# Attention and a gate/up/down network on one core: x of two batches turned by DMA instead of TensorE, and the order around the first weight tiles

## The chip, the cores and the metric

One core of one Trainium2 chip runs the whole kernel. Its engines are TensorE (PE, matrix products), VectorE (DVE), ScalarE (ACT), GpSimd (POOL) and SyncE (SP, which here issues every DMA). The metric is device time in microseconds, the median of several executions. One execution was also profiled; every row below is from it, and times in rows count from the start of its span. PE, DVE, ACT, POOL and SP are the names in the rows; PEld is TensorE's loading of weights, which runs beside its products.

## The reference

x is 4 batches of 512 tokens with 1024 features. With xn = layernorm(x) over the features, the result is x + attention(xn) + network(xn):

```
qkv  = xn @ Wqkv + bqkv                  # 1024 -> 3 x 256, one head
attn = softmax(q k^T / 16) v @ Wo + bo
gate, up = (xn / 128) @ w_gate^T, (xn / 128) @ w_up^T        # 2752 inner columns
inter = trunc(clip(silu(gate) * up * 128, -128, 127))        # int8
net  = trunc(clip((inter @ w_down^T) * 128, -128, 127))      # int8
```

The truncations need gate and up nearly at fp32 precision, so products are made of fp16 parts.

## The kernel before

**Parts.** Every fp32 operand is split into a high fp16 part and a low one, the remainder. A product of two split operands is high x high, high x low and low x high. The gate/up weights lie on a grid that one fp16 part usually holds; each weight tile has a flag (`has_lo`) that says whether its low part is zero, and TensorE reads it into a register and skips the low products. TensorE cannot pass that point of a tile before the flag is there.

**First stage: attention, batch by batch.** x of a batch arrives as four tiles of 128 tokens (`x_at[0..3]`). VectorE takes statistics, ScalarE the root (`std_devs`), VectorE normalises in place (`normalise`). TensorE transposes each tile in eight 128x128 blocks (`transposes`, fp32, into PSUM), ScalarE copies it to the high part (`x_high`), VectorE subtracts for the low part (`x_low`); `xn` then holds x by features. `batch(b)` mixes the transposes of batch b + 1 with the `scores` of batch b, then runs `queries_keys(b + 1)` (96 products of 512 columns), `transpose_probs(b)`, `values(b + 1)` (96 products of 256 columns) and `attend(b)`. ScalarE moves queries and keys out of PSUM (`copy_qk`, two instructions for each of four blocks), and TensorE starts `values(b + 1)` only when the last of them is done (`qk_ok`). SP loads batch b + 1 when the transposes of batch b are done (`xt_ready`).

**Meanwhile GpSimd** makes sums of tokens over the finished `xn` for a scheme that saves a product in eight (`token_sums`, `second_sums`, `more_token_sums`, and at the end `other_sum`, four slices shared with VectorE), and reduces maxima over the partitions.

**Second stage: gate and up.** The 2752 columns are a half tile and 21 tiles of 128. The half tile comes first: four `half_job`s on TensorE, one a batch, with `transpose_probs(3)` and `attend(3)` between them. For each, ScalarE takes silu and a copy, VectorE multiplies and quantises. Then tiles 1 to 21 run as `gate_up(n)`: two `unit`s of six products (`gate_0`, `up_1_second` of the unit before, `up_1_first`, `gate_1_first`, `up_0` of the unit before, `gate_1_second`), 8 or 16 matmuls each, which VectorE and ScalarE turn into `inter` behind them. VectorE and ScalarE also prepare tile n + 1 within tile n: maximum, scales, high part, `off_grid`, four sums of weights, `gu_error`, and the sums from which the flag is made. The maxima of the half tile and of tiles 1 and 2 are taken early, from copies of the weights that wait in the second half of `tx` (`early_half_max`, `early_tile_max(0)`, `early_tile_max(1)`). For the half tile and tile 1 TensorE turns the sums into a row (`low_rows`) and VectorE reduces it (`low_flags`); from tile 2 on GpSimd reduces them (`low_parts`).

**Third stage: down**, eight tiles of 128 output features. The change does not touch it.

The order on each engine is written out by hand; each engine runs its own list and waits on counting semaphores. TensorE ahead of tile 1:

```
for c in range(B):
    if c >= 2:
        pe.wait_ge(inter_ok, c - 1)
    half_job(ps[:, 2 + c % 2, :], c % 2, c).then_inc(gu_ready, 1)
    if c == 1:
        transpose_probs(B - 1)
    if c == 2:
        attend(B - 1)
        low_rows(1, 1, 1)
```

VectorE quantises half job 2, then runs `attn_low(B - 1)` and `low_flags(1, 1, 1)`.

Of the kernel before, what the change touches and what calls it, by code (L numbers as in the profile page):

```python
# [47 lines left out]
def build(nc, eye, x_tok, x_feat, w_qkv, b_qk, b_v, w_gu, w_gu_last, w_down, w_o, b_o, spill, out):  # L48
# [24 lines left out]
    with ExitStack() as ctx:  # L73
# [97 lines left out]

        early_half = sums1.bitcast(F32)[:, 0:GU]
# [62 lines left out]
        early_in_ok = sem("early_in_ok")  # L235
# [59 lines left out]

        T_STEPS = 16 * HK
        MADE_FIRST = T_STEPS + 2 * HK
        T1_STEPS = MADE_FIRST + 22 * HK
        T3_DVE = HK // 2
# [5 lines left out]
        def _(sp):  # L305
# [19 lines left out]
            with sp.Fori(2, B) as b:  # L325

                sp.wait_ge(xt_ready, b * TT)
                load_x(b)

            sp.wait_ge(xt_ready, B * TT)  # L330
# [97 lines left out]
        def _(pool):  # L428
# [62 lines left out]
            def second_sums(k):  # L491

                for i, half in ((2, 0), (1, 1)):
# [59 lines left out]
            pool.wait_ge(xhi_ok, 3 * TT)  # L553
            pool.wait_ge(xlo_ok, 3 * TT)
            for k in range(HK):
                second_sums(k)
            pool.wait_ge(xhi_ok, B * TT)
            pool.wait_ge(xlo_ok, B * TT)
# [6 lines left out]
            low_parts(2, 0)  # L565
            for n in range(3, IT + HT):
# [5 lines left out]
        def _(pe):  # L572
# [40 lines left out]
            def queries_keys(b):  # L613

                pe.wait_ge(xhi_ok, b * TT + TT)
                pe.wait_ge(xlo_ok, b * TT + TT)
                for f in range(2 * DT):
# [66 lines left out]
            def batch(b, flags=False):  # L684


                transposes(b + 1, [0])

                pe.wait_ge(v_ok, b * TT + TT)
                transposes(b + 1, [1])  # L690

                pe.wait_ge(qk_lo_ok, b * 4 + 4)
                scores(b, range(0, 2))
                transposes(b + 1, range(2, TT))

                pe.wait_ge(v_lo_ok, b + 1)
                scores(b, range(2, TT))
                queries_keys(b + 1)
# [20 lines left out]
            with pe.Fori(0, B - 2) as b:  # L719
# [8 lines left out]
            def down_parts_made(h):  # L728

                pe.wait_ge(wlo_ok, 3 * h + (2 * (QKV + IT) + 3))  # L730
                pe.wait_ge(has_lo_ok, h + (IT - 1))
# [22 lines left out]
            for c in range(B):  # L754
                if c >= 2:
                    pe.wait_ge(inter_ok, c - 1)
# [21 lines left out]
            def multiply(bank, w, x, start=False, flag=None, between=None):  # L778

                for k in range(HK):  # L780
                    for part in range(2):
                        if flag is not None and k == HK - 1 and part == 0:
                            if isinstance(flag, int) and flag == 1:
                                pe.wait_ge(early_lo_ok, 2)
                            else:
                                pe.wait_ge(has_lo_ok, flag - 1)
# [1208 lines left out]
```

## Time and profile before

| | us |
|---|---|
| median of 3 runs (945.48 to 946.88) | 946.4 |
| profiled execution, whole | 945.15 |
| its span, first to last instruction | 943.4 |
| TensorE busy / VectorE / ScalarE / GpSimd | 921.6 / 790.8 / 580.5 / 178.4 |
| attention of batch 0, 1, 2 ends (TensorE) | 102.1, 150.0, 197.8 |
| last `half_job` ends | 224.1 |
| first product of tile 2 starts | 251.8 |

The times of single instructions overlap where an engine is pipelined: 12 matmuls in a row of a chain show the pitch, single rows of the timeline show each one's whole length. Idle time of an engine that nobody waits for costs nothing.

### The profile page before, as it was taken

How to read it: one execution, taken by the hardware profiler on the slowest of the kernel's cores; microseconds unless marked ns; L12 is line 12 of the kernel's file. 1: busy time of each engine (PE TensorE's matmuls, PEld its weight loads, DVE VectorE, ACT ScalarE, POOL GpSimd, SP SyncE). 2: the span in 40 equal slices, each digit the busy share in tenths (PEclk: the TensorE clock that was granted, in tenths of full speed). 3: DMA queues.
4: the chain of work that ended last, by engine and by line, in shares of the span. 5: the costliest groups of instructions: out<-in, count | busy, mean ns of one | idle time of the engine just before them, and what ended most of it. 6: DMA issues, size and time to landing. Idle time of an engine off the chain costs nothing.

```text
span 943.4 us, 13812 instructions
## 1 busy us (share of the span) xinstructions
PE 921.6 (98%) x4532; PEld 446.5 (47%) x4532; DVE 790.8 (84%) x1457; ACT 580.5 (62%) x852; POOL 178.4 (19%) x236
## 2 busy tenths in 40 slices
PE   7999999998999999999999999999999999999997
PEld 6566565653444444444444444444444343444443
DVE  7888596577988888888888888888888878998975
ACT  5553434646677766666666666677767555566651
POOL 0008999999000000000000000000000000000000
PEclk8999999998999999999999999999999999999999
DMA  7420200102011111111111111111123774444421
GB/s 269 164 90 1 90 0 22 46 1 90 14 66 64 65 68 67 67 67 67 67 67 67 67 67 67 67 67 67 67 87 114 321 292 157 157 156 156 156 100 45
DMA packets 18745, 87.79 MB, mean 93 GB/s; under 512 B 2320, under 2 KB 3600, under 8 KB 12688
## 3 DMA queue, kind: packets, MB, share of 16 engines
q1 hardware_dynamic: 18704, 87.24, 25.2%
q8 instruction: 26, 0.43, 0.2%
q14 instruction: 15, 0.12, 0.0%
HBM read 67.84 MB, written 18.35 MB: 91 GB/s over the span
## 4 chain that ended last, share of the span: by engine, by line
PE 86%; DVE 7%; DMA 3%; ACT 2%; issue 1%; SPq 0%; ACTq 0%; DVEq 0%
PE ps L789 52%; PE ps L980 12%; PE ps L941 4%; PE ps L619 2%; PE ps L623 2%; PE ps L621 2%; DMA tx<-x_feat 2%; PE ps L667 2%; PE ps L646 2%; PE ps L632 1%; PE ps L634 1%; PE ps L636 1%; PE ps L589 1%; PE ps L600 1%; PE ps L604 1%
## 5 line engine op out<-in xcount | busy, mean ns | idle before, releaser
L789 PE MATMUL ps<-xn,gu_s 128*128 128x512 f16 x672 | 158.8, 379 | 0.2 <-DVE work L1372 0.2
L789 PE MATMUL ps<-xn,gu_w 128*128 128x512 f16 x672 | 152.8, 380 | 4.7 <-DVE has_lo L1121 3.6
L789 PE MATMUL ps<-tx,gu_s 128*128 128x512 f16 x672 | 154.1, 383 | 0.1
L789 PEld LDWEIGHTS ps<-xn,gu_w 128*128 128x128 f16 x672 | 65.8, 98 | 85.1 <-DVE has_lo L1121 4.1
L789 PEld LDWEIGHTS ps<-tx,gu_s 128*128 128x128 f16 x672 | 66.2, 99 | 81.1 <-issue 2.9
L789 PEld LDWEIGHTS ps<-xn,gu_s 128*128 128x128 f16 x672 | 65.7, 98 | 79.5 <-DVE work L1372 0.7
L1360 DVE SCALAR_TENSOR_TENSOR work<-work 128x512 f16<-128x512 f32 (+1 forms) x120 | 84.7, 706 | 4.2
L789 PE MATMUL ps<-tx,gu_w 128*128 128x512 f16 x336 | 79.4, 379 | 0.7 <-DVE work L1378 0.7
L439 POOL PARTITION_ALL_REDUCE has_lo<-lo_sum x28 | 10.5, 374 | 353.7 <-ACT gu_w L1693 253.6
L1353 DVE TENSOR_SCALAR work<-work 128x512 f32<-128x512 f32 (+1 forms) x120 | 51.8, 432 | 26.7 <-ACT work L1763 26.6
L1763 ACT ACTIVATE work<-work 128x512 f32<-128x512 f32 (+1 forms) x88 | 55.0, 625 | 31.0 <-DVE work L1384 21.2
L431 POOL PARTITION_ALL_REDUCE gmax<-wmax x30 | 10.8, 360 | 326.0 <-DVE wmax L1052 239.3
L1816 ACT ACTIVATE work<-ps 128x512 f32<-128x512 f32 x42 | 24.6, 587 | 75.6 <-PE ps L789 75.6
L1693 ACT ACTIVATE gu_w<-gu_in,to_unit_n 128x1024 f16<-128x1024 f32 x42 | 48.2, 1148 | 23.6 <-DVE gu_in L1162 23.5
L980 PE MATMUL ps<-xn,tx 128*128 128x512 f16 x256 | 60.5, 379 | 0.0
L980 PE MATMUL ps<-xn,gu_in 128*128 128x512 f16 x256 | 59.7, 379 | 0.2 <-DMA xn<-spill 0.2
L1688 ACT ACTIVATE gu_w<-gu_in,minor,to_unit 128x1024 f16<-128x1024 f32 x42 | 51.8, 1235 | 10.8 <-DVE to_unit_n L1075 10.8
L1356 DVE TENSOR_SCALAR work<-work 128x512 f32<-128x512 f32 (+1 forms) x120 | 53.6, 447 | 4.1
L1766 ACT ACTIVATE work<-work 128x512 f16<-128x512 f32 (+1 forms) x88 | 54.1, 615 | 0.0
L1162 DVE SCALAR_TENSOR_TENSOR gu_in<-gu_w,unit,gu_in 128x1024 f32<-128x1024 f16 x42 | 52.3, 1287 | 0.0
L789 PEld LDWEIGHTS ps<-tx,gu_w 128*128 128x128 f16 x336 | 32.8, 98 | 40.6 <-DVE work L1378 1.2
L1699 ACT ACTIVATE gu_w<-gu_in,to_unit_n 128x1024 f16<-128x1024 f32 x42 | 47.7, 1137 | 0.0
(225 smaller groups left out, 1763.9 us busy)
## 6 DMA issues: line engine op xcount, KB each, us to landing
gu_in<-w_gu SPq DMA_DIRECT2D x21, 1024.0 KB, 4.8
spare<-w_down SPq DMA_DIRECT2D x7, 1408.0 KB, 7.0
spill<-act_q SPq DMA_DIRECT2D x19, 512.0 KB, 2.6
xn<-spill SPq DMA_DIRECT2D x4, 2048.0 KB, 11.7
tx<-x_feat SPq DMA_DIRECT2D x8, 1024.0 KB, 5.7
gu_in<-x_tok SPq DMA_DIRECT2D x8, 512.0 KB, 3.8
gu_w<-x_tok SPq DMA_DIRECT2D x8, 512.0 KB, 6.3
out<-tx SPq DMA_DIRECT2D x16, 256.0 KB, 2.8
```

The source lines that it names most:

```text
L789: mm = nc.tensor.matmul(ps[:, bank, :], w[k], x[k][part], start=(start and k == 0 and part == 0), stop=(k == HK - 1 and part == 1), skip_g ...
L941: mm = nc.tensor.matmul(ps[:, 2 * c + 1, :], wo_parts[par][:, w_lo, d * P:(d + 1) * P], attn_t[:, a_lo, d, c * CH:(c + 1) * CH], start=(d ...
L980: mm = nc.tensor.matmul(ps[:, 2 * c, :], dn_hi[par][:, n - 1, :], q, start=(opens and i == 0), stop=(closes and i == len(order) - 1))
L1162: nc.vector.scalar_tensor_tensor(gu_in[:, g, :], flat_hi(par, g), unit[:, par, g:g + 1], gu_in[:, g, :], ALU.mult, ALU.subtract).then_inc( ...
L1353: nc.vector.tensor_scalar(rnd[r], mag[r, buf, :], HALVES_UP, HALVES, ALU.add, ALU.max).then_inc(rnd_ok, 1)
L1356: nc.vector.tensor_scalar(tmp[r], rnd[r], HALVES_DOWN, ONES, ALU.subtract, ALU.add).then_inc(floor_ok, 1)
L1360: nc.vector.scalar_tensor_tensor(sgn[r, buf, :], tmp[r], ONES_DOWN, sgn[r, buf, :], ALU.subtract, ALU.mult).then_inc(signed_ok, 1)
L1688: nc.scalar.activation(flat(gu_hi[:, par, g, :, :]), gu_in[:, g, :], ACT.Identity, bias=grid[:, 0:1], scale=to_unit[:, par, g:g + 1]).then ...
L1693: nc.scalar.activation(flat(gu_lo[:, par, g, :, :]), gu_in[:, g, :], ACT.Abs, scale=to_unit_n[:, par, g:g + 1], accum_out=lo_sum[:, par, g ...
L1699: nc.scalar.activation(flat(gu_lo[:, par, g, :, :]), gu_in[:, g, :], ACT.Copy, scale=to_unit_n[:, par, g:g + 1]).then_inc(wlo_ok, 1)
L1763: nc.scalar.activation(mag[r, buf, :], src, ACT.Abs, scale=scale).then_inc(mag_ok, 1)
L1766: nc.scalar.activation(sgn[r, buf, :], src, ACT.Sign, scale=scale).then_inc(sgn_ok, 1)
```

## The change

- x of batches 2 and 3 is no longer transposed by TensorE. ScalarE normalises it in place by tokens (`normalise`, Identity with a scale and a bias, as also for batch 1), then writes the high part by tokens to `x_parts[0]` (`split_high`); VectorE writes the low part to `x_parts[1]` (`split_low`); SP turns each with a transposing DMA into `xn` (`turn`, eight DMAs of 256 KB a batch, counted in `turned`). `x_parts` lies in the second half of `tx`, so the early maxima are taken before. TensorE waits for `turned` ahead of `queries_keys`, and so does GpSimd ahead of `second_sums`.
- `batch(b)` on TensorE, VectorE and ScalarE is written out for each b; for b = 1 and 2 TensorE puts the first block of `queries_keys` between the two halves of `scores`.
- `early_half_max`, `early_tile_max(0)` and `(1)` stand among `qk_low(0)` and before `v_low(0)`.
- The half tile is quantised for two chunks at a time, 128 partitions instead of 64; `half_job` 2 and 3 wait for `silu_ok`. `low_flags(1)` follows the first pair; `attn_low(3)` and `attn_high(3)` move behind tile 2.
- `other_sum`: VectorE one slice, GpSimd three (2 and 2 before).
- Tile 1 is written out (`first_tile`), tile 2's flag comes by `low_rows` and `low_flags`, and `quantise_0(1, 0)` moves into tile 2.

```diff
+        x_parts = [tx[:, 1, i, :, :, :].rearrange("p l k s -> p (l k s)").rearrange("p (t n) -> p t n", t=TT)
+                   for i in range(2)]
...
-        T3_DVE = HK // 2
+        T3_DVE = 1
+        EARLY_FLAGS = 3
...
+            def turn(b):
+                for t in range(TT):
+                    for part, made in enumerate((xhi_ok, xlo_ok)):
+                        sp.wait_ge(made, b * TT + t + 1)
+                        sp.dma_start(xn[:, b, part, :, t * P:(t + 1) * P], x_parts[part][:, t, :],
+                                     transpose=True).then_inc(turned, 16)
+            sp.wait_ge(xt_ready, 2 * TT)
+            load_x(2)
+            turn(2)
+            load_x(3)
+            turn(3)
             sp.dma_start(gu_in[:, 0, :], w_gu_last).then_inc(gu_in_ok, 16)
...  # GpSimd
+            pool.wait_ge(turned, TURNS)
+            second_sums(2, 0)
+            pool.wait_ge(turned, 2 * TURNS)
+            second_sums(1, 1)
...  # TensorE, batch 1 and 2
+                    pe.wait_ge(qk_lo_ok, b * 4 + 4)
+                    scores(b, range(0, 2))
+                    queries_keys(b + 1, [0])
+                    pe.wait_ge(attn_lo_ok, b * DT)
+                    scores(b, range(2, TT))
+                    pe.wait_ge(v_ok, b * TT + TT)
+                    queries_keys(b + 1, range(1, 2 * DT))
...
-                    pe.wait_ge(inter_ok, c - 1)
+                    pe.wait_ge(silu_ok, c - 1)
...  # gate_0
+                if isinstance(n, int) and n == 2 and p == 0:
+                    low_rows(2, 0, sum_bank(0, 1))
...  # VectorE
+            def split_low(b, tiles):
+                for t in tiles:
+                    dve.wait_ge(xhi_ok, b * TT + t + 1)
+                    nc.vector.tensor_tensor(x_parts[1][:, t, :], x_at[t], x_parts[0][:, t, :],
+                                            ALU.subtract).then_inc(xlo_ok, 1)
...
+            qk_low(0, [0])
+            early_half_max()
+            qk_low(0, [1])
+            early_tile_max(0)
+            qk_low(0, [2, 3])
             dve.wait_ge(rescale_ok, 1)
-            copy_v(0, range(0, TT // 2))
-            early_half_max()
-            early_tile_max(0)
-            copy_v(0, range(TT // 2, TT))
+            copy_v(0)
+            early_tile_max(1)
             v_low(0)
...  # VectorE, around tile 1
+            half_inter(0)
+            prob_t_low(B - 1)
+            half_quantise(0)
+            low_flags(1, 1, 1)
+            other_sum_first(0)
+            half_inter(1)
+            gate_0(1, 0, 1)
+            other_sum_rest(0)
+            half_quantise(1)
+            def first_tile():
+                gate_1(1, 0, 1)
+                gu_scales(2, 0)
+                gate_0(1, 1, 1)
+                up_1(1, 0, 1)
+                inter_1(1, 0, 1)
+                off_grid(2, 0)
+                weight_sum(2, 0, 0)
+                for g in range(2):
+                    gu_error(2, 0, g)
+                inter_0(1, 0, 1)
+                for i in (2, 1):
+                    weight_sum(2, 0, i)
+                low_flags(2, 0, sum_bank(0, 1))
+                gate_1(1, 1, 1)
+                weight_sum(2, 0, 3)
+                quantise_1(1, 0, 1)
...  # ScalarE
+            def normalise(b, tiles):
+                for t in tiles:
+                    act.wait_ge(neg_mean_ok, b + 1)
+                    nc.scalar.activation(x_at[t], x_at[t], ACT.Identity, bias=std[:, t:t + 1],
+                                         scale=rstd_x[:, t:t + 1]).then_inc(norm_ok, 1)
+            def split_high(b, tiles):
+                for t in tiles:
+                    act.wait_ge(norm_ok, b * TT + t + 1)
+                    if b == 3 and t == 0:
+                        act.wait_ge(turned, TURNS)
+                    nc.scalar.activation(x_parts[0][:, t, :], x_at[t], ACT.Copy).then_inc(xhi_ok, 1)
...  # ScalarE, batch 0
+                    exps(0)
+                    copy_qk(1, which=[0])
+                    std_devs(2)
+                    copy_qk(1, which=[1])
+                    normalise(2, [0, 1])
+                    split_high(2, [0, 1])
+                    copy_qk(1, which=[2])
+                    normalise(2, [2])
+                    copy_qk(1, which=[3])
+                    split_high(2, [2])
+                    prob_t_high(0)
+                    normalise(2, [3])
+                    split_high(2, [3])
```

## Rows read from the trace of the kernel before

**Rows 1.** The page's busy table: engine, busy us (share of the span) x instructions.

```profile
PE 921.6 (98%) x4532; PEld 446.5 (47%) x4532; DVE 790.8 (84%) x1457; ACT 580.5 (62%) x852; POOL 178.4 (19%) x236
```

**Rows 2.** Waits of TensorE, 0 to 300 us: total, times, longest.

```profile
PE ps L789 <- DVE has_lo L1121: 3.6, 1, 3.6
```

**Rows 3.** Chain of waits, 222 to 262 us: start, length, what.

```profile
230.47 0.34 DVE has_lo L1121
...
232.07 23.10 PE ps L789 x96
255.17 0.52 issue
```

**Rows 4.** Busy time by stretch: length, each engine's busy us, clock, DMA.

```profile
102.10:150.00 47.90, 47.36 (x290) 28.63 (x289) 36.77 (x48) 19.44 (x30) 47.23 (x44) 1.00 0.13 44
150.00:197.80 47.80, 47.48 (x292) 28.73 (x290) 29.36 (x52) 26.75 (x42) 45.03 (x64) 1.00 0.10 34
...
224.10:232.50 8.40, 4.19 (x18) 1.58 (x17) 7.21 (x9) 3.92 (x7) 7.66 (x7) 0.84 0.61 230
232.50:251.80 19.30, 19.30 (x82) 8.38 (x81) 17.23 (x34) 9.95 (x15) 3.63 (x4) 0.89 0.01 3
...
278.00:304.00 26.00, 26.00 (x122) 11.76 (x121) 23.02 (x46) 18.82 (x30) 0.74 (x2) 1.00 0.16 62
...
230.00:235.00 5.00, 3.54 (x8) 1.22 (x9) 3.10 (x5) 2.04 (x4) 4.70 (x5) 0.50 0.04 11
```

**Rows 5.** Chain of waits, 52 to 66 us.

```profile
55.42 1.09 PE ps L589 x8
56.51 2.59 PE ps L646 x12
59.10 0.88 PE ps L589 x8
```

**Rows 6.** VectorE, timeline, 43 to 85 us: start, length, instruction, idle before.

```profile
56.40 1.23 DVE L1228 TENSOR_TENSOR gu_s<-work,gu_s 128x1024 f16<-128x1024 f32 x1 [1.12 <-ACT gu_s L1635]
...
64.89 2.28 DVE L1115 TENSOR_REDUCE early_wmax<-tx 128x2 f32<-128x2048 f32 x1
68.41 1.67 DVE L1216 TENSOR_SCALAR act_q<-act_q,row_inv 128x512 f32<-128x512 f32 x4
70.00 2.47 DVE L1171 BATCH_NORM_STATS2 stats<-gu_in 128x6 f32<-128x512 f32 x4
```

**Rows 7.** VectorE, timeline, 110 to 160 us.

```profile
116.62 4.39 DVE L1216 TENSOR_SCALAR act_q<-act_q,row_inv 128x512 f32<-128x512 f32 x4
```

**Rows 8.** ScalarE by line and shape, 0 to 262 us: busy, mean ns, idle before.

```profile
L1699 ACT ACTIVATE gu_w<-gu_in,to_unit_n 128x1024 f16<-128x1024 f32 x4 | 4.5, 1139 | 0.0
...
L1718 ACT ACTIVATE gu_w<-gu_w,minor,rstd_x 128x1024 f32<-128x1024 f32 x2 | 2.4, 1235 | 0.6 <-DVE minor L1185 0.6
```

**Rows 9.** ScalarE, timeline, 43 to 85 us.

```profile
43.81 0.76 ACT L1628 ACTIVATE work<-ps,bqk,rescale 128x512 f32<-128x512 f32 x1
...
45.14 0.77 ACT L1628 ACTIVATE work<-ps,bqk,rescale 128x512 f32<-128x512 f32 x1
```

**Rows 10.** DMA issues: count, KB each, median us from issue to landing.

```profile
out<-tx SPq DMA_DIRECT2D x16, 256.0 KB, 2.8
...
ident<-eye SPq DMA_DIRECT2D x1, 64.0 KB, 2.0
```

**Rows 11.** GpSimd, timeline, 50 to 262 us.

```profile
74.63 1.14 POOL L458 TENSOR_TENSOR gu_w<-xn 128x512 f32<-128x512 f16 x1 [7.00 <-issue]
...
224.38 1.15 POOL L536 TENSOR_TENSOR spare<-xn 128x512 f32<-128x512 f16 x1 [0.60 <-PE ps L746]
...
230.44 1.15 POOL L536 TENSOR_TENSOR spare<-xn 128x512 f32<-128x512 f16 x1
```

**Rows 12.** VectorE, timeline, 185 to 262 us.

```profile
193.42 1.68 DVE L1136 TENSOR_SCALAR gu_w<-gu_w 128x1024 f16<-128x1024 f16 x2
...
246.00 0.75 DVE L1136 TENSOR_SCALAR gu_w<-gu_w 128x1024 f16<-128x1024 f16 x2
```

More of the change, by code:

```diff
@@ L611, in first_queries_keys, with queries_keys @@
                     mm.then_inc(qk_ready, 1)
[L613 to L617, printed above, removed]
+            def queries_keys(b, which=range(2 * DT)):
+                if b == 1:
+                    pe.wait_ge(xhi_ok, b * TT + TT)
+                    pe.wait_ge(xlo_ok, b * TT + TT)
+                else:
+                    pe.wait_ge(turned, (b - 1) * TURNS)
+                for f in which:
                     for k in range(KT):
@@ L718, in _ @@
             values(0)
-            with pe.Fori(0, B - 2) as b:
+            for b in range(B - 2):
                 batch(b)
@@ L1163, in gu_error, with statistics @@
                                                ALU.mult, ALU.subtract).then_inc(werr_ok, 1)
-            def normalise(b, first=False):
+            def statistics(b):
                 for t in range(TT):
@@ L1229, in v_low, with qk_low @@
                                         ALU.subtract).then_inc(v_lo_ok, 1)
[L1231 to L1232 removed]
+            def qk_low(b, which=range(2 * DT)):
+                for f in which:
                     dve.wait_ge(qk_ok, b * 4 + (f + 1))
@@ L1285, in _ @@
             nc.vector.memset(eps[:, :], EPS).then_inc(eps_ok, 1)
-            normalise(0, first=True)
+            first_normalise()
             qkv_max(0)
@@ L1326, in batch @@
                 prob_t_low(b)
+                if more:
+                    split_low(b + 2, range(TT - 1, TT))
                 if not more:
@@ L1456, in first_half @@
+            def first_half(n, par, before, prepare, late=None):
+                gate_0(n, 0, par)
+                up_1(*before)
+                if late is not None:
+                    quantise_0(*late)
+                inter_1(*before)
+                quantise_1(*before)
+                if prepare:
+                    gu_max(n + 1, 1 - par)
+                else:
+                    dn_max(0, 0, 16, first=True)
+                inter_0(*before)
                 gate_1(n, 0, par)
@@ L1518, in dn_error @@
                            unit[:, par, 0:1], w)
-            tile_b(1, 1, first=True)
-            tile_b(2, 0)
+            first_tile()
+            tile_b(2, 0, late=(1, 0, 1))
+            attn_low(B - 1)
             tile_b(3, 1)
@@ L1621, in flat, with copy_qk @@
                 return a.rearrange("p k c -> p (k c)")
-            def copy_qk(b, bank=0):
-                for f in range(2 * DT):
+            def copy_qk(b, bank=0, which=range(2 * DT)):
+                for f in which:
                     act.wait_ge(qk_ready, b * 4 + (f + 1))
@@ L1749, in batch @@
                 v_high(b + 1)
-            with act.Fori(0, B - 2) as b:
+            for b in range(B - 2):
                 batch(b)
@@ L1782, in half_job @@
-                act.wait_ge(inter_ok, j + 1)
-                magnitude_sign(j, buf, r, sig0[r, buf, :], 1.0, q_ok, j - 1)
-            def low_sums():
-                for g in range(2):
-                    gu_low_sum(1, 1, g)
-            half_job(0, lambda: prob_t_high(B - 1))
-            half_job(1, low_sums)
+                act.wait_ge(gu_ready, c + 1)
+                nc.scalar.activation(sig0[r, i, :], ps[r, bank, :], ACT.Silu, scale=descale[r, 0, 0:1])
+                nc.scalar.activation(mag[r, i, :], ps[o, bank, :], ACT.Copy,
+                                     scale=descale[o, 0, 1:2]).then_inc(silu_ok, 1)
@@ L1791, in _, with half_magnitude @@
+            def half_magnitude(i):
+                act.wait_ge(inter_ok, 2 * i + 2)
+                nc.scalar.activation(mag[:, i, :], sig0[:, i, :], ACT.Abs).then_inc(mag_ok, 2)
+                nc.scalar.activation(sgn[:, i, :], sig0[:, i, :], ACT.Sign).then_inc(sgn_ok, 2)
+            half_silu(0)
+            half_silu(1)
+            prob_t_high(B - 1)
+            half_magnitude(0)
+            for g in range(2):
+                gu_low_sum(1, 1, g)
+            half_silu(2)
             for g in range(2):
```

255 lines of the change are left out of this document (136 added, 119 removed).

## Prediction

> **What bounds the kernel now.** I read the page's busy table first: TensorE is busy for 921.6 of 943.4 us [rows 1]. The change can therefore gain only what it takes off TensorE itself, or what it takes out of the 22 us in which TensorE idles, and a row on another engine matters only where TensorE waits for it. TensorE's waits of the first 300 us come second: once the kernel runs, one stands out, 3.6 us before the flag of tile 1 (`has_lo`) [rows 2]. The chain of waits puts the first in its place: `low_flags(1)` on VectorE ends at 230.8, behind `half_job` 2's quantising and `attn_low(3)`; then the flag is read, and from 232.07 the tile runs [rows 3]. The table by stage shows what that stall costs besides: after the stall the granted clock is 0.50 of full speed (1.2 of 2.4 GHz) from 230 to 235, and 0.84 and 0.89 in the two stretches of tile 1, against 1.00 around them [rows 4].
>
> **The gain of the part that turns x by DMA.** TensorE loses the transposes of batches 2 and 3, eight tiles of eight. One tile takes 1.06 us with the clock up [rows 5], so 8.5 us go. In the two batch stretches from 102.1 to 197.8 TensorE idles 0.54 and 0.32 us, mostly for `x_low` [rows 4]; nothing there waits for it any more: 0.9 us.
>
> **The gain at tile 1.** Two edits put the flag early: `half_job` 2 and 3 wait for `silu_ok` instead of `inter_ok`, and the half tile is quantised two chunks at a time, with `low_flags(1)` straight after the first pair and `attn_low(3)` behind tile 2. From the last `half_job` (224.1) to the first product of tile 2 (251.8) TensorE takes 27.7 us for 96 matmuls. Twelve take 2.59 [rows 5], so 96 take 20.7, and one reading of the flag 0.52 [rows 3]: 21.2. If the flag is there in time, 6.5 us go, the lost clock included. It should be: `low_rows(1)` is issued ahead of `half_job` 3, which has 16 matmuls (3.5 us), and 15 more stand before the flag is asked for; VectorE's own work in front of `low_flags(1)` no longer waits for chunk 2. Gains together: 8.5 + 0.9 + 6.5 = 15.9 us.
>
> **The maxima moved up: a loss of 0.9.** `early_tile_max(1)` is 2.28 us and ran at 64.89, where VectorE had room. It now stands ahead of `v_low(0)`, before which VectorE idled 1.12 us [rows 6]; so `v_low(0)` and `x_low(1)` behind it come 1.1 us later. TensorE started the third tile's transposes at 59.10 [rows 5], some 0.3 after the first `x_low` (1.2 us, begun at 57.6) had released them; it loses about 0.9. The maximum of tile 1 and that of the half tile move into idle time before `copy_v`, which costs nothing as long as `v_ready` comes at 54.4; without that cover they cost at most their 2.28.
>
> **ScalarE's normalising: a loss of 1.5.** Each of batches 1 to 3 gets four Identity and, from batch 2, four Copy to fp16: 1.24 and 1.14 us each by their nearest rows, of 1024 elements in SBUF [rows 8]. VectorE sheds four normalisations, and takes `split_low` in the place of `x_low`. For batch 1 this lies beside `values(0)`, between the last `copy_qk(0)` and the transposes: free. In batches 0 and 1 it interleaves with `copy_qk`, whose last copy TensorE needs before `values(b + 1)`. Count for batch 0 from the start of `queries_keys(1)`, 63.7 in the old trace (59.10, two tiles, 2.59 of scores). `soft_normalise` starts at 4.7, as before [rows 6]. GpSimd now starts earlier: its 7.0 us of idle "issue" before the first token sum followed its last reduction [rows 11], and that reduction is now 10 us earlier. Beside GpSimd the four scalings took 4.39 us, without it 1.67 [rows 6, 7]; I take 3.2. Then statistics (twice 2.47), aggregates, root and scales 1.9: ScalarE starts to normalise at 14.7. Two Identity, two Copy, the third `copy_qk` (1.33 for its two instructions [rows 9]), one Identity and the fourth `copy_qk` end at 23.3. TensorE is there at 96 x 0.216 + 1.75 = 22.5. I take 1.0 us, from 0 (scalings uncontended) to 2 (all contended). The same count for batch 1, from the end of its scores, ends even; I take 0.5, from 0 to 1.5. In batch 2 the half tile's work is split around `copy_qk(3)` and ends in time.
>
> **The transposes by DMA: cover and limit.** Eight DMAs of 256 KB a batch go through SP's one queue, each behind the wait for its tile's high or low part, and `load_x(3)`, then `w_gu_last`, queue behind them. The first of batch 2 can leave at 19 us of the count above. TensorE asks for all eight before `queries_keys(2)`, at 38.4 (attention of batch 0 ends at 102.1) + 1.0 + 2.6 = 42. Window: 23 us, or 2.9 a DMA if none overlaps another; the last leaves at about 36, and has 6. For batch 3 the same count gives 27. No row shows a transpose by DMA. The nearest of its size, a plain store, lands 2.8 us after issue; the far end is a block-by-block course, eight times the 2.0 us of the one 128x128 tile, 16 us [rows 10]. I take 2.8 without overlap: 22.4, and nothing is lost. `load_x(3)` then has some 4 us to spare before `statistics(3)` is due.
>
> That course has a rule beside it. The Trainium skill ("VectorE: DVE Perf Modes", The three transpose paths) gives 390 ns for a 128x128 block on TensorE and 1309 by DMA, and its rules for authors choose TensorE where the result may lie in PSUM. This trace's eight blocks in 1.06 us are 0.13 us each, quicker than the page says. By the page's DMA figure, block after block, one DMA would take an estimated 10.5 us and the kernel would end near 1053 us.
>
> **Tile 1 on VectorE: a loss of 1.5.** `first_tile` puts tile 2's scales, high parts, errors, sums and a flag by `low_rows(2)` on TensorE into tile 1, where GpSimd still runs: its three slices, 6.06 us from one to the next [rows 11], begin with the last `half_job` and last 18 us, against 12 before. Beside GpSimd the grid step of two parts takes 1.68 us, without it 0.75 [rows 12]. Counted through, the second `gu_error` ends 0.5 us before its `gu_low_sum` is needed if nothing is contended; with everything contended `low_rows(2)` stalls TensorE 2.3 us, after up to 0.8 at the two `gate_1` products. I take 1.5, from 0 to 4 (with some clock lost). GpSimd's slices end some 5 us before `up_1_second(1, 1)`. What is late next, `quantise_0(1, 0)` and `attn_low(3)` (3 us), falls into tile 2 and is covered: in a steady tile TensorE is busy without a gap while VectorE has 3 of 26 us free [rows 4]. Against it, tile 2's flag by GpSimd goes. `low_rows(2)` itself: 0.2.
>
> **Sum.** -15.9 + 0.9 + 1.0 + 0.5 + 1.5 + 0.2 = -11.8 us. The profiled run took 945.2 us (span 943.4, 1.8 around it), so it would take 933.4; the median of the three runs lies 1.2 above it, and 946.4 - 11.8 gives **934.6**. With every loss but the certain 1.1 at nothing it is 931.6; with all at their upper ends (0.9 + 2 + 1.5 + 4 + 0.2 = 8.6) 939.1.
>
> **Rivals.** *Slower: the transposes by DMA follow one another too slowly.* The place is TensorE's wait before `queries_keys(2)` and again before `queries_keys(3)`; the price is 16T - 50 us for T us a DMA. It bites from 2.9, and decides the sign at T = 3.9, where it has eaten the 11.8. For it: one queue, no row of such a transfer, and only 1.1 us between the store's 2.8 and that point. Against it: 2.8 is a latency, and plain DMAs of this trace overlap. At T = 6 the stall is 46 us: 981. At the far end, T = 16, it is 206: 1141, the block-by-block course. Chance of T over 4.0: 0.16, of which 0.05 for block by block (8 blocks a DMA, whose own time from rows is that 1141). *TensorE's clock falls.* If one of the new waits lasts as long as the one removed, the clock goes down with it, as it did to 0.84 there; that returns up to 3 us to tile 1 and 2 to a batch: 939 to 944. Against it, all waits counted are under 2.5 us. Chance 0.11. *The gain is hidden*: T between 3.8 and 4.0 with the counted losses leaves the kernel within 0.2% of before, 945 to 948. Chance 0.03.
>
> **Chances.** The forecast, 931 to 939.5, has 0.70. All cases together: range 931 to 945, which leaves out about 0.19. Faster by over 0.2% (1.9 us, about what three runs can tell from none) 0.81, same 0.03, slower 0.16.
>
> **What would show it.** The profile after should have no transposes of x after the first 61 us; attention of batch 2 ending near 190.5 instead of 197.8; the first product of tile 2 near 240; no wait for `has_lo` at tile 1; a granted clock of 1.00 there. The transposes' issue-to-landing time is the number to look at first: under 2.9, or overlapping, and the batches hold; above, TensorE waits on DMA at `queries_keys`. Waits of `values` for `copy_qk` over 2 us, or of `low_rows(2)` over 2.5, would make the forecast too low.

## The result and the profile after

The changed kernel takes 941.6 us (median of 5 runs, 939.1 to 942.0) against 946.4 for the kernel before on the same chip: a ratio of 0.9948, with a 95% interval of 0.9933 to 0.9963. That is 4.8 us faster. The sign is as forecast. The time lies inside the range for all cases (931 to 945) but outside that of the forecast itself (931 to 939.5): 11.8 us were forecast, 7.0 of them are missing, and what follows says where they went. The profiled run took 941.7 us, with a span of 939.9.

The page's busy table of the kernel after, to set against [rows 1]: TensorE gave up 6.3 us of work. Batches 1 and 2 alone gave up 8.0 (from 47.36 and 47.48 busy [rows 4] to 43.30 and 43.53 in the table by stage below); 0.9 came back ahead of `values(0)` (37.23 to 38.17 busy), where the granted clock was 0.92 before and 0.89 after, and 0.4 in tile 1 (23.48 to 23.84).

```profile
PE 915.3 (97%) x4470; PEld 439.9 (47%) x4470; DVE 779.7 (83%) x1436; ACT 587.8 (63%) x858; POOL 190.2 (20%) x240
```

TensorE's waits of the kernel after, 0 to 300 us (total, times, longest). The 3.6 us for `has_lo` of [rows 2] is gone. In its place stand 3.5 us for L1425, which is `gate_1` on VectorE, 1.5 us for L1420, `gate_0`, and 2.2 us for L1725, the last `copy_qk` of batch 1 on ScalarE. No row names a transfer for the turned x (the 2.5 us for `ident` is the start of the kernel).

```profile
PE ps L810 <- DVE work L1425: 3.5, 1, 3.5
...
PE ps L732 <- DMA ident<-eye: 2.5, 1, 2.5
PE ps L643 <- ACT act_q L1725: 2.2, 1, 2.2
PE ps L810 <- DVE work L1420: 1.5, 1, 1.5
```

The table by stage of the kernel after: length, busy time of each engine, granted clock, DMA. The first three stretches begin at the first product of `values(0)` and end with the attention of batches 0, 1 and 2. Batches 1 and 2 fell from 47.90 and 47.80 [rows 4] to 43.30 and 43.53 us, with TensorE busy all the time. In the first stretch TensorE idles 3.2 of 61.46 us. The last three rows are most of tile 1, which took 27.7 us before and takes 28.8 now: TensorE idles half of 230 to 236.5, and behind that the granted clock is 0.64 for 8 us. The 96 matmuls need 20.7 us without a wait and at the full clock; the waits of 1.5 and 3.5 make 5.0 of the other 8.1, and the 3.1 left over are what the slow clock cost.

```profile
44.87:106.33 61.46, 58.25 (x386) 38.05 (x385) 46.41 (x59) 36.41 (x48) 41.62 (x36) 1.00 0.33 76
106.33:149.63 43.30, 43.30 (x258) 25.26 (x256) 34.11 (x45) 22.78 (x33) 42.85 (x35) 1.00 0.40 101
149.63:193.16 43.53, 43.53 (x260) 25.44 (x258) 25.42 (x48) 21.35 (x37) 41.25 (x59) 1.00 0.07 25
...
219.14:230.00 10.86, 9.39 (x44) 4.12 (x43) 8.73 (x8) 4.58 (x8) 10.24 (x10) 1.00 0.39 141
230.00:236.50 6.50, 3.04 (x15) 1.18 (x12) 6.20 (x7) 0.22 (x1) 6.12 (x6) 0.91 0.00 1
236.50:244.50 8.00, 7.95 (x24) 3.07 (x25) 5.61 (x14) 5.59 (x8) 2.11 (x3) 0.64 0.00 0
```

What VectorE does in front of `gate_1(1, 0)`, from its timeline after (start, length, line): two steps of chunk 3's difference (L1487, L1489), `half_inter(1)` (L1460), `gate_0` (L1420), the difference's other three steps (L1494 to L1498), `half_quantise(1)` (L1466 to L1476), `gate_1` (L1425). The step at L1476 is two instructions of 64 partitions; one of 64x512 of that line's kind took 0.29 us alone before. The gate's own operand was ready at 230.2, when ScalarE's `copy_part3` (229.62, 0.60) ended; VectorE came to it at 235.80, and TensorE had run out of work at 233.0.

```profile
219.41 0.91 DVE L1487 TENSOR_TENSOR spare<-xn 128x512 f32<-128x512 f16 x1 [3.11 <-PE ps L767]
220.35 1.53 DVE L1489 TENSOR_TENSOR spare<-spare,xn 128x512 f32<-128x512 f32 x1
221.81 1.64 DVE L1460 TENSOR_TENSOR work<-work 128x512 f32<-128x512 f32 x1
225.21 0.69 DVE L1420 TENSOR_TENSOR work<-ps,work 128x512 f32<-128x512 f32 x1 [1.76 <-ACT work L1927]
225.81 1.11 DVE L1494 TENSOR_TENSOR spare<-spare,xn 128x512 f32<-128x512 f32 x1
226.96 1.26 DVE L1496 CAST xn<-spare 128x512 f16<-128x512 f32 x1
228.25 1.52 DVE L1498 TENSOR_TENSOR xn<-spare,xn 128x512 f16<-128x512 f32 x1
229.70 1.38 DVE L1466 TENSOR_SCALAR work<-work 128x512 f32<-128x512 f32 x1
231.18 0.64 DVE L1468 TENSOR_SCALAR work<-work 128x512 f32<-128x512 f32 x1
231.92 1.47 DVE L1471 SCALAR_TENSOR_TENSOR work<-work 128x512 f16<-128x512 f32 x1
233.42 2.35 DVE L1476 TENSOR_SCALAR act_q<-work 64x512 f16<-64x512 f16 x2
235.80 0.69 DVE L1425 TENSOR_TENSOR work<-ps,work 128x512 f32<-128x512 f32 x1
```

GpSimd's timeline after, against [rows 11]: the last reduction has moved from 67 to 58.71, and the 7.0 us without a visible instruction behind it moved along, so the token sums begin at 66.98 instead of 74.63. The three slices begin at 219.85, one every 6.5 us, and end at 238.8: beside all of the VectorE rows above.

```profile
58.71 1.26 POOL L446 PARTITION_ALL_REDUCE early_gmax<-early_wmax  x1 [7.93 <-DVE early_wmax L1138]
66.98 1.14 POOL L469 TENSOR_TENSOR gu_w<-xn 128x512 f32<-128x512 f16 x1 [7.01 <-issue]
...
219.85 1.48 POOL L547 TENSOR_TENSOR spare<-xn 128x512 f32<-128x512 f16 x1
```

And the row that [rows 10] could not have, DMA issues after: 16 transposes of 256 KB, 3.3 us from issue to landing in the median.

```profile
xn<-tx SPq DMA_TRANSPOSE x16, 3.3
```

### The profile page after: what moved, and what is told of

It reads as the page before. It is cut to its first block, busy times and chain, and to the rows that moved or that the text cites. A ratio compares the mean times of both kernels' runs of the same rounds, so it can differ in the third digit from the quotient of the medians.

```text
span 939.9 us, 13448 instructions
## 1 busy us (share of the span) xinstructions
PE 915.3 (97%) x4470; PEld 439.9 (47%) x4470; DVE 779.7 (83%) x1436; ACT 587.8 (63%) x858; POOL 190.2 (20%) x240
## 4 chain that ended last, share of the span: by engine, by line
PE 81%; DVE 10%; ACT 4%; DMA 3%; issue 2%; SPq 0%; ACTq 0%; DVEq 0%
PE ps L810 48%; PE ps L1003 12%; PE ps L964 4%; PE ps L678 2%; DMA tx<-x_feat 2%; PE ps L657 2%; PE ps L643 2%; PE ps L647 1%; PE ps L645 1%; PE ps L630 1%; PE ps L634 1%; PE ps L632 1%; PE ps L608 1%; PE ps L612 1%; DVE stats L1193 1%
## 5 line engine op out<-in xcount | busy, mean ns | idle before, releaser
L1413 DVE SCALAR_TENSOR_TENSOR work<-work 128x512 f16<-128x512 f32 x116 | 80.3, 693 | 4.0
L1406 DVE TENSOR_SCALAR work<-work 128x512 f32<-128x512 f32 x116 | 49.0, 422 | 25.0 <-ACT work L1882 25.0
L1882 ACT ACTIVATE work<-work 128x512 f32<-128x512 f32 x84 | 52.5, 624 | 26.4 <-DVE work L1437 21.2
L1003 PE MATMUL ps<-xn,gu_in 128*128 128x512 f16 x256 | 59.7, 379 | 0.5 <-DMA xn<-spill 0.5
L1409 DVE TENSOR_SCALAR work<-work 128x512 f32<-128x512 f32 x116 | 49.5, 427 | 4.0
L1884 ACT ACTIVATE work<-work 128x512 f16<-128x512 f32 x84 | 51.7, 616 | 0.0
```

The source lines that it names most:

```text
L1003: mm = nc.tensor.matmul(ps[:, 2 * c, :], dn_hi[par][:, n - 1, :], q, start=(opens and i == 0), stop=(closes and i == len(order) - 1))
L1406: nc.vector.tensor_scalar(rnd[r], mag[r, buf, :], HALVES_UP, HALVES, ALU.add, ALU.max).then_inc(rnd_ok, 1)
L1409: nc.vector.tensor_scalar(tmp[r], rnd[r], HALVES_DOWN, ONES, ALU.subtract, ALU.add).then_inc(floor_ok, 1)
L1413: nc.vector.scalar_tensor_tensor(sgn[r, buf, :], tmp[r], ONES_DOWN, sgn[r, buf, :], ALU.subtract, ALU.mult).then_inc(signed_ok, 1)
L1882: nc.scalar.activation(mag[r, buf, :], src, ACT.Abs, scale=scale).then_inc(mag_ok, 1)
L1884: nc.scalar.activation(sgn[r, buf, :], src, ACT.Sign, scale=scale).then_inc(sgn_ok, 1)
```

## The experiments

All times below are medians, each against runs of the kernel before on the same chip; the numbers in brackets are the ratio of the two and its 95% interval. The change itself has 0.9948 (0.9933 to 0.9963). By these intervals VectorE's order, no slices, tile 1 mended, tile 1 and batch 0 mended, and difference last are faster than the change, and copies first is slower; the others can't be told from it by their times, and are read from their profiles. The table sums up the profiles. A to C are lengths in TensorE's timeline: A from the first product of `values(0)` to the end of attention 0, B from there to the end of attention 2 (A included), C from the end of the last `half_job` to the first product of tile 2. D goes from the first product of `values(0)` to the first of `up_1_second(1, 1)`, a little into tile 2. Starting at `values(0)` takes out the kernel's first 45 us, which differ from run to run (last section).

| kernel | A | B | C | D | median against before |
|---|---|---|---|---|---|
| before | 58.4 | 154.1 | 27.7 | 212.2 | |
| after | 61.5 | 148.3 | 28.8 | 207.0 | -4.8 |
| maximum put back | 58.4 | 145.2 | 22.2 | 205.4 | -5.8 |
| VectorE's order in tile 1 | 63.3 | 150.2 | 22.7 | 203.8 | -8.6 |
| no slices on GpSimd | 63.4 | 150.2 | 20.7 | 200.8 | -11.1 |
| slices late | 63.2 | 150.0 | 20.7 | 205.7 | -5.9 |
| batches alone | 63.2 | 150.0 | 27.7 | 207.8 | -4.1 |
| copies first | 65.5 | 152.3 | 27.5 | 209.7 | -2.1 |
| the two orders together | 64.6 | 151.4 | 22.4 | 204.6 | -5.9 |
| transposes sent twice | 63.2 | 151.1 | 27.2 | 208.3 | -4.2 |
| tile 1 mended | 63.4 | 150.2 | 21.6 | 203.6 | -10.0 |
| tile 1 and batch 0 mended | 59.1 | 145.9 | 21.8 | 201.3 | -11.2 |
| difference last | 59.1 | 145.9 | 20.7 | 201.0 | -10.7 |
| token sums held | 59.7 | 146.9 | 25.6 | 205.9 | -5.7 |

In three of these kernels tile 2 still loses time behind the mark D. Counted from `values(0)` to the 49th product of tile 2 (32 products further on), before takes 219.1 us, after 213.9, maximum put back 214.0, slices late 214.3 and token sums held 213.3.

**Batches alone.** From the half tile on, everything is as in the kernel before (GpSimd's two slices, `has_lo` for tile 1, the old half tile).

> The part for the batches alone: x of batches 2 and 3 by DMA, ScalarE's normalising and the maxima moved up, with everything from the half tile on as in the kernel before. Theory 1: the whole gain of the change is this part. By the stages of the two profiles the batches give 5.8 us (counted from the first values product to the end of attention of batch 2) and the stages from the half tile to tile 2 give back 0.8; so this kernel takes 946.1 - 5.8 = 940.3, no more than the full change. Rival: both parts gain about half, and the half tile's new order is worth 2 us or more that the stages don't show; then this kernel takes 943 or more.

941.3 us (0.9961, 0.9947 to 0.9975): 4.1 us faster. So the part for the batches is all that the change gains, as far as the runs can tell. The part for tile 1, which the forecast gave 4.8 us net, shows 0.7 us in the medians with overlapping intervals, and a small loss in the profiles: from the end of attention 2 to the mark D this kernel takes 57.8 us and the change 58.7 (D less B). The rows of this kernel show the old wait at tile 1:

```profile
PE ps L810 <- DVE has_lo L1142: 3.6, 1, 3.6
PE ps L810 <- issue: 0.5, 1, 0.5
```

**Tile 1: VectorE's order.** Chunk 3's difference, with the two waits ahead of it, goes behind the gates.

```diff
-other_sum_first(0)
 half_inter(1)
 gate_0(1, 0, 1)
-other_sum_rest(0)
 half_quantise(1)
...
 gate_1(1, 0, 1)
 gu_scales(2, 0)
+other_sum_first(0)
 gate_0(1, 1, 1)
...
 for g in range(2):
     gu_error(2, 0, g)
+other_sum_rest(0)
```

> VectorE's order at tile 1 alone is changed: half_inter(1), gate_0(1,0) and half_quantise(1) go ahead of chunk 3's difference, whose five steps are split, two behind gu_scales(2,0) and three behind the second gu_error. Theory 1 (the order): the waits of 1.47 and 3.52 us come from the difference standing ahead of gate_0 and gate_1; without it in front gate_1(1,0) runs by about 230.5, both waits go, the granted clock stays at 1.00, the stretch from the last half_job to the first product of tile 2 falls from 28.8 to about 23.5, and the kernel gains 5: 936.5. Rival (contention only): with GpSimd's slices beside it VectorE is too slow in any order; the waits move on to low_rows(2) or gate_0(1,1), 2 to 3 us of them, and the gain is at most 2: 939.5.

937.5 us (0.9904, 0.9889 to 0.9918). The wait for `gate_1` is gone, 1.7 us for the two `gate_0` are left, and the clock stays up (1.00): tile 1 takes 22.7 us. The order decides what TensorE waits for.

**Tile 1: GpSimd's slices left out**, so chunk 3's difference is missing in three of its four slices.

> GpSimd's three slices of chunk 3's difference are left out, with TensorE's wait for them; the products that take them read chunk 3 as it stands, so this part of the computation is missing and the time is that of tile 1 without GpSimd beside VectorE. Theory 1 (contention): other_sum_rest takes 1.8 us instead of 3.9 and half_quantise(1) 2.5 to 3 instead of 6.1, gate_1(1,0) runs by 230.5, both waits go, the clock stays at 1.00, the stretch from the last half_job to tile 2 is about 23 instead of 28.8: 936. Rival (the work in front of gate_1 is too long by itself): the steps stay within 20% of what they take now, gate_1 waits 2 us or more, and at most 2 us come back: 939.5.

935.1 us (0.9886, 0.9872 to 0.9901). With the order of the change untouched, TensorE waits for nothing in tile 1, and the 96 matmuls take 20.72 us (218.84 to 239.56), the 20.7 of the forecast. The same VectorE steps as above, in this kernel's timeline:

```profile
219.11 0.69 DVE L1484 TENSOR_TENSOR spare<-xn 128x512 f32<-128x512 f16 x1 [3.11 <-PE ps L765]
219.84 0.69 DVE L1486 TENSOR_TENSOR spare<-spare,xn 128x512 f32<-128x512 f32 x1
220.52 0.69 DVE L1457 TENSOR_TENSOR work<-work 128x512 f32<-128x512 f32 x1
223.13 0.69 DVE L1417 TENSOR_TENSOR work<-ps,work 128x512 f32<-128x512 f32 x1 [1.91 <-ACT work L1924]
223.73 0.68 DVE L1491 TENSOR_TENSOR spare<-spare,xn 128x512 f32<-128x512 f32 x1
224.45 0.43 DVE L1493 CAST xn<-spare 128x512 f16<-128x512 f32 x1
224.91 0.69 DVE L1495 TENSOR_TENSOR xn<-spare,xn 128x512 f16<-128x512 f32 x1
225.52 0.42 DVE L1463 TENSOR_SCALAR work<-work 128x512 f32<-128x512 f32 x1
226.05 0.43 DVE L1465 TENSOR_SCALAR work<-work 128x512 f32<-128x512 f32 x1
226.57 0.69 DVE L1468 SCALAR_TENSOR_TENSOR work<-work 128x512 f16<-128x512 f32 x1
227.30 0.61 DVE L1473 TENSOR_SCALAR act_q<-work 64x512 f16<-64x512 f16 x2
228.31 0.69 DVE L1422 TENSOR_TENSOR work<-ps,work 128x512 f32<-128x512 f32 x1 [0.40 <-ACT work L1928]
```

The two gates, which take one operand from PSUM, last 0.69 us beside GpSimd and without it; the other rows, whose operands all lie in SBUF, last up to four times as long beside it (2.35 against 0.61 us). The difference, `half_inter`, `half_quantise` and `gu_scales` (2.8 us after, 1.1 here) together take 16.6 us in the kernel after and 7.1 here: 9.5 us more. Three slices on VectorE itself would be 3 x 3.18 = 9.5 us (the five steps of one, uncontended). So VectorE gained nothing by giving three slices to GpSimd, as long as it had such steps to do beside them. The Trainium skill ("SBUF — State Buffer", Who interferes with whom) says which VectorE instructions share a port pair with GpSimd: those with two inputs in SBUF, and copies and `tensor_scalar` in a 2-port mode; those with at most one SBUF input outside these modes do not. The trace agrees: the gates kept their time, and so did `bn_stats`, which reads one operand from SBUF, 2.46 us for four beside GpSimd's token sums and 2.47 ahead of them [rows 6].

**Tile 1: the slices begin behind `gate_1(1, 0)`.**

> One wait more on GpSimd: its three slices of chunk 3's difference begin only when gate_1(1,0) has run. Everything is computed. Theory 1 (contention): the two waits at gate_1_first and up_1_second of tile 1 go as without the slices, but the slices, 6.3 us each, now end 19 us behind gate_1, near 249, while the product that needs them is asked for near 246: a new wait of about 3 us there, part of which the contended errors and sums of tile 2 share: 938.5 to 940. Rival (the work in front of gate_1 is too long by itself): the old waits stay and the new one comes on top: 943 to 945.

940.2 us (0.9941, 0.9928 to 0.9954). Up to tile 2 there is no wait (20.7 us again, with all the work done), but the contention has only been moved: off_grid takes 2.67 instead of 0.75 us, and TensorE now waits at the start of tile 2.

```profile
PE ps L693 <- ACT gu_w L1789: 2.7, 1, 2.7
PE ps L811 <- POOL xn L555: 1.3, 1, 1.3
PE ps L811 <- issue: 0.7, 1, 0.7
```

These three settle tile 1: order and contention are both needed. Ten us of VectorE's work stood ahead of `gate_1`, and it was ten us because GpSimd ran beside it.

**Batch 0: `early_tile_max(1)` put back** behind `exponent_biases(0)`.

> The one line early_tile_max(1) goes back behind exponent_biases(0), where the kernel before had it; all else is as changed. Theory 1: the early maximum does two things, it holds up v_low(0) and x_low(1) by 0.8 us, and through GpSimd's last reduction it brings the token sums forward by 7.7 us, onto soft_normalise(0) and statistics(2), which makes the 2.2 us wait of values(1) for the last copy_qk. Then soft_normalise(0) takes about 1.7 us for four again (4.97 now), the wait falls under 0.5, and the kernel gains 0.8 + 2 = 2.8 us: 938.8. Rival: the wait comes from ScalarE's own order, with normalise(2, [2]) ahead of the last copy; then it stays near 2 and only 0.8 comes back: 940.8.

940.3 us (0.9947, 0.9931 to 0.9963). In the batches theory 1 holds: the four scalings take 1.68 us, both waits of batch 0 are gone, and the batches are 3.1 us shorter than in the change (B). But all of it is lost later, which I had not counted: GpSimd starts its sums at 74.63 again while TensorE is 4 us earlier, so its slices begin at 229.67 instead of 219.85 and last until 249.2. Tile 1 is the shorter for it (22.2 us), but the slices meet tile 2, and by its 49th product this kernel has no lead left over the change (214.0 against 213.9 us).

```profile
PE ps L692 <- ACT gu_w L1789: 3.6, 1, 3.6
PE ps L810 <- POOL xn L555: 2.5, 1, 2.5
```

**Batch 0: GpSimd's token sums held** until `soft_normalise(0)` has run, the maximum left where the change has it.

> The changed kernel with one wait more: GpSimd's token sums start only when soft_normalise(0) has run; the early maximum stays where the change put it. Theory 1 (the token sums beside soft_normalise(0) make the 2.2 us wait): the four scalings take 1.7 us instead of 5, the wait of values(1) falls under 0.5, the wait of 0.9 before queries_keys(1) stays, and attention of batch 0 ends 59.2 us after the first values product instead of 61.5. GpSimd is 5 us later, so part of it can be lost again in tile 1: 939 to 941. Rival (the place of the maximum on VectorE makes it): the scalings stay at 4 us or more and the wait at 2: 941.6.

939.7 us (0.9939, 0.9919 to 0.9959). This takes the maximum and the token sums apart. `soft_normalise(0)`, in the kernel after and in this one:

```profile
70.44 4.97 DVE L1254 TENSOR_SCALAR act_q<-act_q,row_inv 128x512 f32<-128x512 f32 x4
```

```profile
70.07 1.68 DVE L1255 TENSOR_SCALAR act_q<-act_q,row_inv 128x512 f32<-128x512 f32 x4
```

The wait for `copy_qk` is gone, and the 0.9 at the third tile's transposes stays. So the early maximum costs 0.9 by itself, and the 2.2 us came by way of GpSimd, whose sums it let start beside the scalings.

**Batch 0: the copies first.** ScalarE does `copy_qk(1, which=[2, 3])` right behind `normalise(2, [0, 1])`.

> ScalarE's order in batch 0 alone is changed: the last two copy_qk(1) run right behind the first two normalisations of batch 2 and ahead of their split_high. GpSimd starts as early as in the change, so soft_normalise(0) stays at 5 us. Theory 1 (late statistics push the copies back only because normalisations and splits stand ahead of them): the copies end at 87.5, ahead of TensorE's question at 88.3, the 2.2 us wait goes, the transposes of the first two tiles leave 3 us later and still in time: 939.4. Rival: the delay is handed on, to the transposes (a wait of queries_keys(2) for them) or to VectorE's qk_low, and nothing or under 1 us comes back: 941 to 942.

943.3 us (0.9976, 0.9964 to 0.9989): slower than the change. The rival was right that the delay is handed on, though to another place and at a higher price than it gave. The wait for the copies is gone, but `split_low(2)` on VectorE now waits for the later splits, ahead of `prob_t_low(0)`, and `attend(0)` waits for that:

```profile
PE ps L678 <- DVE act_q L1281: 3.6, 1, 3.6
```

**The two orders together**, with `gu_scales(2, 0)` and `gu_high(2, 0)` brought forward.

> The order of the copies as in the run of that alone and VectorE's order at tile 1 as in the run of that alone, and besides gu_scales(2,0) moves ahead of gate_0(1,0) and both gu_high(2,0) ahead of copy_part3(1,0). Theory 1 (each wait had its own cause, and they add): 937.5 less 2.2 for the copies and less 1.7 for the two waits for gate_0 that were left in tile 1: 933.6, with the stretch from the last half_job to tile 2 near 21.5. Rival (beside GpSimd's slices VectorE has too much to do before tile 2's flag): the wait moves on to low_rows(2), 1.5 us or more: 935.5.

939.5 us (0.9932, 0.9916 to 0.9949). Tile 1 is at 22.4 us, but batch 0 carries the handed-on wait of the last run (3.8 us at `attend(0)`); the sum of the parts was not had.

**The transposes of batch 2 sent twice.**

> Each of the eight transposes of batch 2 is sent twice, the second time into batch 3's place, which its own transposes overwrite later; so the queue carries 16 of 256 KB in the window of 23 us. Theory 1 (they overlap, and what paces them is ScalarE's and VectorE's parts): the last one is issued 2 to 4 us later than now, near 105, TensorE asks near 109, no wait for them appears and the time stays at 941.6. Rival (the queue carries one at a time, at about the 3.3 us of issue to landing): 16 take 53 us, TensorE waits 25 us or more at queries_keys(2): 965 or more.

941.2 us in one run, no wait for the transposes. SP issues sixteen of them in 23.0 us, 1.4 us each, from the queue's timeline of this kernel:

```profile
83.81 1.34 SPq L335 DMA_TRANSPOSE xn<-tx  x1
85.20 1.32 SPq L338 DMA_TRANSPOSE xn<-tx  x1
...
105.46 1.34 SPq L338 DMA_TRANSPOSE xn<-tx  x1
106.85 1.06 SPq L313 DMA_DIRECT2D gu_in<-x_tok  x2
```

Each lands 3.4 us after its issue, so two or three are under way at a time, and the price of one is 1.4 us, well under the 2.9 at which the forecast's window would close. Only batch 1 got 1.1 us longer, with 0.9 us of a second wait for `copy_qk`; `load_x(3)` queues behind the transposes. The block-by-block rival is out: eight blocks in 1.4 us are 0.18 us a block. The Trainium skill ("VectorE: DVE Perf Modes", The three transpose paths) has 1309 ns for one 128x128 block by DMA; for the pace of transposes that overlap, the measurement decides.

**Tile 1 mended** on two engines: on ScalarE `copy_part2(1, 0)` ahead of `half_magnitude(1)` and `gu_high(2, 0)` earlier; on VectorE `gate_0` and `gu_scales(2, 0)` ahead of `half_quantise(1)`, `gate_1` ahead of its last step, and the difference behind them.

> The batches stay as changed; at tile 1 the order is mended on two engines. VectorE: half_inter(1), gate_0(1,0), gu_scales(2,0), the first three steps of half_quantise(1), gate_1(1,0), its last step, two steps of chunk 3's difference, gate_0(1,1), and the other three steps behind the second gu_error. ScalarE: copy_part2(1,0) ahead of half_magnitude(1), both gu_high(2,0) ahead of copy_part3(1,0). GpSimd's three slices run beside it as before. Theory 1 (order decides which of VectorE's steps wait, and with the short gates in front TensorE has none): no wait but the 0.7 us for reading tile 2's flag, clock 1.00, the stretch from the last half_job to tile 2 near 21 instead of 28.8, and tile 2 keeps it: 934.5. Rival (the contention costs its 5 to 6 us in any order): the wait turns up at low_rows(2) or at the first product that needs chunk 3's difference, 2 us or more: 937.

936.1 us (0.9893, 0.9877 to 0.9910): 10.0 us faster than before, between the two theories in the profile: besides the 0.7 us for reading tile 2's flag, 0.7, 0.5 and 0.3 us of waits are left.

**Tile 1 and batch 0 mended.** Besides, in batch 0:

```diff
 # ScalarE
 normalise(2, [0, 1])
+copy_qk(1, which=[2, 3])
 split_high(2, [0, 1])
+prob_t_high(0)
 # then normalise and split_high of tiles 2 and 3
 # VectorE
+qk_low(1)
 split_low(2, [0, 1])
+prob_t_low(0)
+split_low(2, [2, 3])
```

> The kernel with the mended order at tile 1, and batch 0 mended on two engines: ScalarE does the last two copy_qk(1) right behind the first two normalisations, then two splits, prob_t_high(0), and the third and fourth tile; VectorE does qk_low(1) first, then split_low of two tiles, prob_t_low(0), and split_low of the last two. Theory 1: the copies end before TensorE asks, prob_t_low(0) ends at about 97 against 98.7 when attend(0) asks, the last transpose is issued near 102 against 106: both waits are gone and 2.2 us come on top of the other kernel: 932.3. Rival (ScalarE and VectorE are full in batch 0, and the 2.2 us turn up again at attend(0), at scores(1) or at queries_keys(2)): no more than 0.5 us: 934.

935.0 us (0.9879, 0.9859 to 0.9899), 11.2 us faster than before. A is down to 59.1, and neither the copies nor `attend(0)` hold TensorE. Of the 4.3 us by which the batches are shorter than with tile 1 mended alone (B), two come back by D: GpSimd's slices begin only 1.2 us earlier after `values(0)` and so reach further into tile 1, beside `off_grid` of tile 2 (2.12 us, against 1.71 with tile 1 mended alone and 0.75 uncontended), behind which the errors come later.

```profile
PE ps L692 <- ACT gu_w L1801: 2.1, 1, 2.1
PE ps L810 <- DVE work L1426: 0.9, 1, 0.9
```

**The difference last**, wholly behind the errors of tile 2, and `inter_0(1, 0)` behind `weight_sum(2, 0, 3)`.

> On top of both mended orders, VectorE's slice of chunk 3's difference goes wholly behind the two gu_error of tile 2, and inter_0(1,0) behind weight_sum(2,0,3). Theory 1 (TensorE's last waits in tile 1, 2.1 us at low_rows(2), 0.9 for gate_0(1,1) and 0.5 for the flag, come from the two contended steps of the difference, 2.5 us, that stand ahead of off_grid and the errors): the errors end 2.5 us sooner, the three waits go, and the kernel gains 2.5 to 3 us: 932.2. Rival (the slice comes too late there): the first product that needs chunk 3's difference waits as long as low_rows(2) did: 934.5 to 935.

934.7 us (0.9886, 0.9870 to 0.9903): no better. Tile 1 itself is without a wait (20.7), but `low_rows(2)` still waits 1.5 us and the flag 1.3. The rival's size is right, though the wait is for the flag's chain and not for the difference. VectorE has too much to do in these 25 us while GpSimd runs; which slice does least harm where is left open.

## Why the prediction was right in its sign and missed the size

Sum of the steps as forecast: batches 7.0 us better (8.5 + 0.9 - 0.9 - 1.0 - 0.5), tile 1 5.0 better (6.5 - 1.5), `low_rows(2)` 0.2 worse. Measured, from `values(0)`: batches 5.8 better, the half tile's stretch 0.3 better, tile 1 1.1 worse, the start of tile 2 0.2 better; 5.2 in the profiles, 4.8 in the medians. So 1.2 us are missing in the batches and 6.1 in tile 1.

- **Transposes off TensorE: right in kind; the size came out by luck.** Batches 1 and 2 are 8.9 us shorter; 8.5 and 0.9, less 0.5 for batch 1, had been forecast. The idle 0.9 is gone, but the transposes were worth 8.0 us of TensorE's busy time and not 8.5 (a tile was taken at 1.06 us; [rows 5] show 1.09 and 0.88), and the 0.5 did not come up, as TensorE has no wait in batch 1. The two misses cancel.
- **The transposes by DMA: right that they hide, wrong in the size.** A single one takes longer to land (3.3 us against 2.8), but they overlap, at 1.4 us from one issue to the next when nothing else holds them, and the rival with 0.16 did not come up.
- **The maximum moved up: right by itself (0.87 us against 0.9), and a consequence was undersized.** That GpSimd would begin earlier beside `soft_normalise(0)` was in the count, with 3.2 us for the scalings and 1.0 for the wait; they took 4.97 us and the wait 2.18, beyond the upper end of its range, 2. In the six other profiles with the same batch 0 the wait was 2.2 to 2.4 us and A is 63.2 to 63.4 us instead of 61.5; in all six the granted clock from 80 to 110 us is 0.94, against 1.00 in the kernel after. So the price is 3 to 5 us, where 1.9 with the maximum had been forecast, and the 1.2 us missing in the batches are the mild case.
- **The flag at tile 1: right.** `low_flags(1)` ran at 215.89, and the wait for `has_lo` is gone.
- **"Tile 1 on VectorE: a loss of 1.5, from 0 to 4": this is the step that failed.** Against the 21.2 us forecast without a loss, tile 1 took 28.8: a loss of 7.6 us. I looked for the damage at the end of the tile (`gu_error`, `low_rows(2)`), where VectorE was in fact free of GpSimd again, and allowed "up to 0.8 at the two `gate_1` products". The damage was in front of `gate_1`: the difference and `half_quantise(1)` stood there, whose rows before were partly uncontended, and beside GpSimd they take 12.2 us instead of 5.3 (6.33 + 5.84 against 3.18 + 2.15). TensorE waited 1.47 and 3.52 us, and the clock fell. The run without the slices shows the contention, the run with the other order shows the place.
- **The rival "TensorE's clock falls" is what happened**, at the place and with the condition that it named: a new wait as long as the one removed (3.52 against 3.60) took the clock with it, to 0.88 over tile 1, as before. It had 939 to 944 and a chance of 0.11. It was too low, since nothing but the count of VectorE's steps stood against it, and that count was short.

With both faults mended the kernel takes 935.0 us, near the 934.6 that was forecast for the change itself: the gains were there, and the new waits had eaten them. That the two figures come so close is partly luck, since this kernel has other orders than the change and waits that the forecast did not have (2.1 us at `low_rows(2)`, 0.9 for `gate_0`).

## What to carry to other kernels

When work moves between VectorE and GpSimd, count VectorE's steps from SBUF to SBUF at the length that rows show beside GpSimd (here 16.6 us for 7.1 in sum, single wide steps up to four times as long), and at their own length only those that kept it (here the steps that read PSUM, and `bn_stats`); then look for the short step that TensorE waits for behind them, and put it first. An edit that lets another engine start earlier must be followed to what that engine then runs beside. A removed wait is no gain if a new one of its length takes the clock down again, as 3.5 us did here; the waits of 2.2 to 2.4 us in batch 0 did so in six profiles and not in a seventh.

## What the runs showed of the chip beyond that

The kernel's first 45 us vary for a reason that is none of the edits made for the experiments. All kernels run the same work on TensorE up to `values(0)`, and the kernel with the late slices differs from the kernel after nowhere before 200 us, yet the first product of `values(0)` starts at 41.75 to 45.52 us in the fourteen profiles. The stretch from 20 to 27 us in the kernel before, the kernel after and the run with the late slices (the column before the last two is the granted clock):

```profile
20.00:27.00 7.00, 5.88 (x20) 2.29 (x20) 5.70 (x12) 3.84 (x4) 0.36 (x1) 0.65 0.84 304
```

```profile
20.00:27.00 7.00, 5.88 (x15) 2.11 (x15) 5.77 (x12) 3.79 (x5) 0.36 (x1) 0.50 0.82 309
```

```profile
20.00:27.00 7.00, 5.98 (x28) 2.76 (x29) 5.79 (x12) 3.69 (x5) 0.36 (x1) 1.00 0.84 279
```

TensorE is as busy in each, but the clock has risen to 2.4 GHz in the third and is still at 1.2 in the second; `values(0)` starts at 43.72, 44.87 and 41.75. These starts lie up to 3.8 us apart, and the runs of one kernel by a like amount (2.9 us for the kernel after), which is why the stages above are counted from `values(0)`. What makes the clock rise earlier or later there stays open.

GpSimd's 7 us without an instruction behind its last `PARTITION_ALL_REDUCE` follow the reduction wherever it goes (7.01 and 6.82 us in the kernel after and with the maximum put back, with the token sums at 66.98 and 74.63). When the token sums are held, the pause passes under the wait: they begin at 71.94, as soon as `soft_normalise(0)` ends.
